# A transformer block of three stages on one core: how the bias strips are copied, when tokens are loaded, and in which steps the near bias is made

**Profiler page.** The page is one execution under the profiler, slowest core; times in us unless marked ns, Lnnn a source line. Parts: engine busy times, 40 slices in busy tenths (PEclk is TensorE's granted clock), DMA queues, the critical chain, the costliest instruction groups (busy, mean ns, idle before and its releaser), DMA issues.

```text
span 2524.6 us, 63176 instructions
## 1 busy us (share of the span) xinstructions
PE 2297.1 (91%) x24460; PEld 880.3 (35%) x24460; DVE 1957.8 (78%) x3260; ACT 1982.1 (79%) x3604; POOL 810.4 (32%) x1083
## 2 busy tenths in 40 slices
PE   4898887988999999999999999999999999999945
PEld 1232223422532543453333333332222442532535
DVE  7987895697689679668889889889999779689310
ACT  1797776886989977877778778788988989988922
POOL 1462432344262261322433302312232042241252
PEclk7899888997999999999999999999999999999967
DMA  5345436434423744745445444321221512612535
GB/s 152 96 153 145 79 79 170 140 93 118 126 81 94 201 128 112 187 120 162 108 129 148 110 135 109 88 58 36 69 50 49 158 43 58 167 41 57 144 88 134
DMA packets 322308, 278.80 MB, mean 110 GB/s; under 512 B 79212, under 2 KB 267436, under 8 KB 321976
## 3 DMA queue, kind: packets, MB, share of 16 engines
q1 hardware_dynamic: 310744, 266.37, 39.0%
q0 software_dynamic: 11264, 8.40, 1.9%
HBM read 202.91 MB, written 84.02 MB: 114 GB/s over the span
## 4 chain that ended last, share of the span: by engine, by line
PE 59%; DVE 18%; DMA 6%; issue 6%; SPq 5%; ACT 3%; POOL 3%; POOLq 0%; DVEq 0%
PE psum L1028 20%; DVE maxes L1314 13%; PE psum L963 11%; PE psum L990 9%; PE psum L1146 4%; PE psum L1011 4%; PE psum L1157 4%; ACT probs L1210 3%; DMA neg_max<-max_parts 2%; SPq L518 2%; DVE biased L1319 2%; PE psum L1081 2%; DMA q_staged<-neg_max 1%; DMA m_y<-sorted_tokens 1%; PE psum L1087 1%
## 5 line engine op out<-in xcount | busy, mean ns | idle before, releaser
L1210 ACT ACTIVATE probs<-psum 128x512 f32<-128x512 f32 x3072 | 1657.7, 598 | 317.9 <-PE psum L990 177.9
L1314 DVE TENSOR_REDUCE maxes<-psum 128x2 f32<-128x1024 f32 x1216 | 1429.1, 1215 | 292.4 <-PE psum L963 290.2
L1028 PE MATMUL psum<-probs,v_ones 128*9 128x256 f32 (+1 forms) x11520 | 947.9, 401 | 0.0
L963 PE MATMUL psum<-k_staged,q_staged 48*128 48x512 bf16 x3072 | 613.8, 396 | 86.4 <-DVE maxes L1314 60.8
L990 PE MATMUL psum<-q_staged,k_staged 51*128 51x512 bf16 (+1 forms) x3072 | 631.9, 384 | 37.1 <-DMA q_staged<-neg_max 21.0
L1319 DVE CUSTOM_DVE_ANT_0 biased<-psum,strips 128x512 bf16<-128x512 f32 x640 | 411.5, 686 | 99.1 <-PE psum L963 93.4
L963 PEld LDWEIGHTS psum<-k_staged,q_staged 48*128 48x128 bf16 x3072 | 147.8, 93 | 757.7 <-DVE maxes L1314 409.0
L750 POOL CAST max_parts<-max_turned 128x32 bf16<-128x32 f32 x96 | 20.3, 212 | 1020.8 <-DVE max_turned L1357 1020.8
L990 PEld LDWEIGHTS psum<-q_staged,k_staged 51*128 51x128 bf16 (+1 forms) x3072 | 258.4, 95 | 196.4 <-ACT probs L1210 62.0
L1028 PEld LDWEIGHTS psum<-probs,v_ones 128*9 128x9 f32 x11520 | 171.1, 88 | 386.9 <-issue 297.6
L1011 PE MATMUL psum<-near,ident_b 64*64 64x256 bf16 (+4 forms) x3840 | 149.3, 251 | 0.0
(11 more groups left out here) (150 smaller groups left out, 1386.5 us busy)
## 6 DMA issues: line engine op xcount, KB each, us to landing
m_w<-in_w SPq DMA_DIRECT2D x240, 256.0 KB, 3.4
near<-bias_near SPq DMA_DIRECT2D x128, 240.0 KB, 4.4
q_staged<-q_parts SPq DMA_DIRECT2D x96, 192.0 KB
k_staged<-k_parts SPq DMA_DIRECT2D x96, 192.0 KB
strips<-bias_strips SPq DMA_DIRECT2D x64, 288.0 KB, 3.4
q_parts<-p_part SPq DMA_DIRECT2D x23, 384.0 KB
k_parts<-p_part SPq DMA_DIRECT2D x23, 384.0 KB
bias_cuts<-bias_window SPq DMA_DIRECT2D x32, 240.0 KB, 3.5
```

The source lines that it names most:

```text
L963: last = pe.matmul(slots[at % 2][:, s, :], k.qst[u % STAGED][rows_, i, qtile * P:(qtile + 1) * P], k.kst[u % STAGED][rows_, i, chunk * HAL ...
L1028: last = pe.matmul(heads_bank[32 * j:32 * j + VC, columns], k.v[:, batch_of(u) * KT + kt, u % QUADS * 4 + j, :], probs[:, step % 3 * 4 + j ...
L1210: act.activation(probs[:, step % 3 * 4 + e % 4, :], bank[:, :], ACT.Exp).then_inc(taken, 1)
L1314: dve.reduce_max(maxes[u % 2][:, half, 2 * i:2 * i + 2, t, chunk], slot, AX.X).then_inc(drained, 1)
```

**Old kernel.**

- median of 3 runs: 2529.06 us (2525.1 to 2532.25)
- the profiled execution: 2526.46 us
- its span, first to last instruction: 2524.6 us
- mean granted TensorE clock: 0.956
- busy: PE, VectorE (DVE), ScalarE (ACT), GpSimd (POOL): 91%, 78%, 79%, 32%
- DMA: packets; of these under 512 bytes: 322308; 79212
- chain that ended last, by engine: PE 59%, DVE 18%, DMA 6%, issue 6%, SP's queue 5%, ACT 3%, POOL 3%

**Computes.**

```python
x = x + 0.5 * ffn(layernorm(x))          # stage 0
x = x + attention(layernorm(x))          # stage 1: 16 heads of 8 channels, with a relative position bias
x = x + 0.5 * ffn(layernorm(x))          # stage 2
# ffn(x): x = x + attention(layernorm(x)) without bias
#         x = x + moe(layernorm(x)): each token goes to the one of 8 experts with the highest gate,
#         gelu(token @ w1[e]) @ w2[e], hidden size 512
# attention: softmax(q k^T * scale + bias) v, bias[h, q, k] = table[bucket(k - q), h] in stage 1 only
```

**Modification.** It does four things.

1. A strip copy takes 8 partitions' rows of all 16 heads, 1152 elements each, in place of one head's 128 rows in 8 pieces of 144 elements. The layout in DRAM becomes head, partition, column. There are 16 copies as before, in the same steps.
2. `m_y` becomes two buffers with a semaphore each; the first two trips of a set are loaded 4 and 3 steps before its first trip, and each later one two trips ahead.
3. `NEAR_STEPS` becomes 61, 109, 125, 181: quads 0 and 3 are made in other steps, with their loads and stores.
4. For all outputs but the last two, the reciprocals, their store, their load and POOL's product come one step later. PE's step stays.

```diff
-NEAR_STEPS = [8 * w + 5 for w in (WINDOWS + 3, WINDOWS + 5, WINDOWS + 7, 2 * WINDOWS + 3)]
+NEAR_STEPS = [8 * w + 5 for w in (WINDOWS - 1, WINDOWS + 5, WINDOWS + 7, 2 * WINDOWS + 6)]
...
-        k.strips = dram("bias_strips", [QUADS, P, 4, STRIP], BF16)
+        k.strips = dram("bias_strips", [H, P, STRIP], BF16)
...
-    y = k.sb("m_y", [P, SLOTS, C])
+    y = [k.sb(f"m_y{p}", [P, SLOTS, C]) for p in range(2)]
...
-        sp.dma_start(strips[u % 2][:, j, :], k.strips[u % QUADS][:, j, :]).then_inc(strips_in[u % 2], 16)
+        sp.dma_start(strips[u % 2][:, j, :], k.strips[u % QUADS * 4 + j]).then_inc(strips_in[u % 2], 16)
...
-    def shear_strip(sp, quad, piece):
+    def shear_strip(sp, piece):
-        run, j = STRIP // 8, piece
-        sp.dma_start(k.strips[quad][:, j, :].rearrange("p (o c) -> o p c", o=8), bass.AP(
-            k.strip_dram.tensor, (quad * 4 + j) * RELS + P + STRIP_AT, [[run, 8], [-1, P], [1, run]])
-                     ).then_inc(strips_cut, 16)
+        rows_ = P // (QUADS * STRIP_CUTS)
+        p = piece * rows_
+        sp.dma_start(k.strips[:, p:p + rows_, :], bass.AP(
+            k.strip_dram.tensor, P + STRIP_AT - p, [[RELS, H], [-1, rows_], [1, STRIP]])).then_inc(strips_cut, 16)
...
-        at, p = set_index[n, b], set_index[n, b] % 2
+        at, p, done = set_index[n, b], set_index[n, b] % 2, trip_index(n, b, trip)
         if trip == 0:
             sp.wait_ge(scattered[p], (at // 2 + 1) * KT * 16)
-        if at or trip:
-            before = (n, b, trip - 1) if trip else (*SETS[at - 1], TRIPS - 1)
-            sp.wait_ge(taken, seat[("m_turn", *before)] + 1)
-        sp.dma_start(y[:, :, :], k.sorted[p].rearrange("(t p) c -> p t c", p=P)[:, trip * SLOTS:(trip + 1) * SLOTS, :]
-                     ).then_inc(m_in, 16)
+        if done >= 2:
+            sp.wait_ge(taken, seat[("m_turn", *trip_key(done - 2))] + 1)
+        sp.dma_start(y[done % 2][:, :, :], k.sorted[p].rearrange("(t p) c -> p t c", p=P)[
+            :, trip * SLOTS:(trip + 1) * SLOTS, :]).then_inc(m_in[done % 2], 16)
...
-            if since == (-3 if last else -5):
+            if since == (-3 if last else -4):
                 store_recips(sp, n, b, h)
-            if since == (-2 if last else -4):
+            if since == (-2 if last else -3):
                 load_recips(sp, n, b, h)
...
-            if step == first - 4:
-                load_tokens(sp, n, b, 0)
+            for trip in range(2):
+                if step == first - 4 + trip:
+                    load_tokens(sp, n, b, trip)
             for trip in range(TRIPS):
                 if step == trip_step(n, b, trip) + 2:
-                    if trip + 1 < TRIPS:
-                        load_tokens(sp, n, b, trip + 1)
+                    if trip + 2 < TRIPS:
+                        load_tokens(sp, n, b, trip + 2)
...
-            if since == (-1 if (n, b, h) in LAST else -2):
+            if since == -1:
                 pool_heads(pool, n, b, h)
...
-            if step == output_step(n, b, h) - (3 if (n, b, h) in LAST else 6):
+            if step == output_step(n, b, h) - (3 if (n, b, h) in LAST else 5):
                 dve_heads(dve, n, b, h)
```

More of the change, by code:

```diff
@@ L284, in stages @@
     gathered = [k.sem(f"gathered{p}") for p in range(2)]
-    m_in, m_stored, finished = (k.sem(s) for s in ("m_in", "m_stored", "finished"))
+    m_in, m_stored, finished = [k.sem(f"m_in{p}") for p in range(2)], k.sem("m_stored"), k.sem("finished")
     w1_in, w2_in = [k.sem(f"w1_in{p}") for p in range(2)], [k.sem(f"w2_in{p}") for p in range(2)]
@@ L675, in sp_between @@
             elif piece < QUADS * (CUTS + STRIP_CUTS):
-                shear_strip(sp, *divmod(piece - QUADS * CUTS, STRIP_CUTS))
+                shear_strip(sp, piece - QUADS * CUTS)
         for quad in range(QUADS):
@@ L1133, in pe_tokens_turn @@
         bank = open_bank(pe, "m_turn", n, b, trip)
-        pe.wait_ge(m_in, (set_index[n, b] * TRIPS + trip + 1) * 16)
+        pe.wait_ge(m_in[trip_index(n, b, trip) % 2], (trip_index(n, b, trip) // 2 + 1) * 16)
         for r in range(SLOTS):
-            last = pe.transpose(bank[:, r * P:(r + 1) * P], y[:, r, :], k.ident[:, :])
+            last = pe.transpose(bank[:, r * P:(r + 1) * P], y[trip_index(n, b, trip) % 2][:, r, :], k.ident[:, :])
         last.then_inc(scored, 1)
```

**Outcome.** Run time went down by 1.3%.

The changed kernel took 2495.45 us (median of 4 executions, 2494.38 to 2497.01), the kernel before, run beside it, 2530.28 us. The ratio is 0.9866 with a 95% interval of 0.9849 to 0.9883: 1.3% faster, 34 us. The forecast was 2467 us, with a range up to 2491: the direction is right, and the gain is little more than half of what was booked. The profiled execution took 2495.02 us (the one of before 2526.46).

The account below looks back on a forecast made before the run. PE was taken as the bound almost everywhere, with early losses from waits and the lower clock. Terms -16 - 19 - 22.5 - 5 + 3 = -59.5 us, from 2526.46 us, gave 2467 us, range 2450 to 2491.

Parts of the forecast that it names:

- part 4, "Heads one step later": Second halves of outputs: L610 goes out later, PE's L1096 waits 1.6 us at 1150; +3 us (bounds 0 and +27).
- The rival "heads": All eleven second halves lose about 1.5 us and 3.4 us of clock each; +27, 2491 us; chance 0.03.
- the tail: In the tail, 4.3 of PE's 23.8 us of waits for m_y go, and a little clock; -5 us.
- Strips, -16: Strip copies in larger pieces: shorter SP issues, L597 out near 239 us; -16 of 20.3 us lost.
- Near bias, -19: Quads 0 and 3 at steps 61 and 181 no longer hold VectorE's L1560; -19 of 20.8 us lost.
- the rival: Quad 0's copies still run at step 67 and hold VectorE's row maxima L1348; +5, 2472 us; chance 0.04.
- Tokens, -22.5: Earlier loads cut PE's waits for m_y in both sets, from 10.2 to 5.2 and 6.8 to 1.9 at trip 0; -22.5 us.
- The 64-step stretches: Sign of being right: between output projections of the first batches, 64 steps take some 195 to 200 us.
- Wrong if L1096 waits in most batches: Sign of being wrong: PE's output projection L1096 waits in most batches.

Follow-up runs that it names:

- split_first: The changed kernel with POOL's split (L812 to L815) written ahead of product L766, SP's order untouched; 2473.79 us, ratio 0.9778 to the kernel before.
- strips_only: The kernel before with only the new strip copies added; 2512.26 us, ratio 0.9930.
- near_moved: split_first with the 48 copies L532 and L541 issued two a step and quads 1 and 2 at steps 117 and 141; 2464.47 us, ratio 0.9732.
- strips_near: The kernel before with the new strip copies and the moved near bias quads, without token buffers or later heads; 2480.90 us, ratio 0.9797.
- near_only: The kernel before with only near bias quads 0 and 3 moved to steps 61 and 181; 2505.52 us, ratio 0.9901.
- cuts4: split_first with the 48 copies L532 and L541 issued two a step and each quad's cut loaded in four issues, not eight; 2461.75 us, ratio 0.9722.

**Why the prediction was wrong.**

**The step that failed is part 4, "Heads one step later": +3.** It costs 22.8 us in the change and 17.7 alone. The instruction counts and SP's delay were right (L610 2.6 us later, booked 2.7). The error was to follow L610 to one reader, PE's L1096, and to measure the slack there. The same section of the prediction names L766 on POOL, and the order on POOL behind it (split, then the parts of the maxima) could have been read from the order of the program or from the trace: 725.60 to 734.22 in one piece, with a wait of 1.4 us for the maxima already standing behind it. The slack there was below zero. The prediction asked what stands behind a waiting instruction on SP, and did not ask it on POOL. split_first shows that this was the path: with SP's order untouched, putting the split ahead of L766 brings 22.3 us back. L1096 does wait as forecast (1.5 us near 1115 us, where 1.6 was booked, and 2.9 at step 76), but that is the smaller share. The rival "heads" had nearly the right price, +27, for another reason: not eleven second halves at PE, but four batches through POOL, and step 76. That its number came close is chance. It had been given 0.03.

**The other terms.** Booked for parts 1 to 3 and the tail: 62.5 us. Measured: 56.7. Put together: 2467 + 19.8 (part 4) + 5.8 (the rest) + 2.6 (the profiled execution of before lay below the median) = 2495.2 us, against 2495.45 measured. That it closes is no further evidence: both terms are differences to this same kernel, so it only shows how the miss divides. Some seven tenths of it are part 4.

1. Strips, -16: 17.7 alone (interval 13 to 23). In the changed kernel waits of 2.8 and 1.6 us were left at step 63. L597 went out at 241.79, predicted near 239, behind the eight cuts of part 2 (1.4 us of this the changed kernel was late from unit 1 on); without cuts there, in strips_only, the longest wait is 1.1 us. Larger pieces and another first dimension came together, so no run tells which of the two made the copies quick. The chain that was drawn is right: long issues, late L597, VectorE at L1381. It waited 8.13 us and now 2.34. L498 never took over 1.34 us to issue.
2. Near bias, -19: 25.0 alone, including the stores' share of the tokens' waits and in spite of a wait of 14.3 us at step 62 (8.6 before) that part 1 shortens. With strips 51.4, against 35 booked for both and some 10 of part 3's waits for the stores. L1560 took at most 0.225 us in all eight sets, as forecast. By the rule of the Trainium skill, "SBUF — State Buffer", section "Who interferes with whom", that a GpSimd instruction which reads SBUF holds a VectorE instruction with two SBUF inputs, L1348 would have been held at step 67 if the copies still ran. It took 0.22 us at 261.56 us, since they had ended at 260.5. So the rival did not come, but near_moved shows what it describes: 2.77 us at 487.85, beside the copy. The copies themselves were 5 us later than booked (246.4 to 260.5, booked 241 to 255), since POOL stood 6.58 us for the cuts; the first L1096 had 1.4 us in hand all the same.
3. Tokens, -22.5, and the tail, -5: This term was too large: 5.3 us beside the other parts and 3.0 alone, and some 10 of what it booked came with part 2. m_y is waited for at trip 0 only, 2.7 us in the first set where 5 were forecast, and not visibly in the second. But a wait came that was not foreseen: the stores and cuts of quads 1 and 2 stand ahead of L597 at step 123, and VectorE waits 4.09 us. It had been hidden, as strips_near shows: while PE waited for tokens, L597 had time. In the tail only 2.4 us of 5 came. There the result's store seems to be next, ScalarE from 2461 us:

```profile
2461.73 0.49 ACT L1298 ACTIVATE m_out<-psum 128x384 f32<-128x384 f32 x1 [4.67 <-DMA expert_out<-m_out]
```

   The waits of L1146 for m_yt, which follows it on ScalarE, grew from 4.1 to 7.3 us in total. That a second m_out would help was not tried.

**The range** ended at 2491 since only one rival at a time was let in. Part 4's bound of +27 was in the text, and the forecast with it in place of +3 gives exactly 2491; with 6 us of anything else it lies outside.

**Checks that were named.** The 64-step stretches came out at 208.8 and 192.0 us, against 195 to 200: the first still has the waits at steps 76, 111 and 127. "Wrong if L1096 waits in most batches" asked at the wrong place. The check that would have caught it is the stretches of the later batches, which should not have changed at all.

**What to carry to other kernels.**

When a DMA goes out later, follow it to every engine that waits for it, and on each of them down the queue to the next result that somebody else needs: here 2.6 us at L610 were still 2.5 us at L756, the ninth POOL instruction from L766 on (L766 counted), and PE paid there. If independent work stands behind a wait in an in-order queue, put it ahead: one swap on POOL was worth as much as undoing the whole edit. Measure the parts of a combined change alone and together, since one part can lose something that another restores (the near bias at step 62 without the quick copies) and one part can spend what the others earn.

**What was not expected of the hardware.**

- A DMA with large pieces of its own takes longer to issue on SP beside DMAs with small pieces: in steps 54 to 58 the cut L551 takes 0.59 us to issue beside copies with pieces of 2304 bytes (strips_near), and 2.34 to 3.43 us beside copies with pieces of 288 bytes (near_only). The two kernels differ in these copies alone.
- A larger store can hold the queue longer than two small ones: 64 partitions at a time up to 2.18 us an issue, 32 partitions at most 1.01 us in cuts4; the medians are 0.60 and 0.56. What else moves counts as well: beside the old strip copies, in near_only, stores of 32 partitions took up to 3.98 us.
- A PE wait of 3.9 us for the carried maxima is followed by a stretch at the lower clock (1.2 GHz): from 700 to 704 us the granted clock of the changed kernel is 0.59. In the same steps of the kernel before, with a wait of 1.4 us, the stretch of 197.6 us has a mean of 1.00. The wait of 1.9 us at step 335 of the kernel before was followed by a lower clock too: 0.71 from 1162.9 to 1166.9 us.
- POOL's copy holds a small VectorE instruction with both inputs in SBUF until the copy ends: L1349, 0.17 us in the median, took 2.77 us in near_moved. The plain product L766 does it as well: in the changed kernel L1348 took 1.28 us at 684.91, beside L766 (684.88, 1.27 us).
